# Padding rows written behind each expert's last token, and a reordered front, in a convolution, attention and mixture-of-experts kernel

**Profiler page.** One profiled execution on the slowest core, in us unless ns is written; L12 is line 12 of the kernel. 1 busy time (PEld: TensorE's weight loads), 2 busy tenths in 40 slices (PEclk: granted clock), 3 DMA queues, 4 the chain that ended last, 5 costly groups with the idle time before them and its releaser, 6 DMA issues.

```text
span 473.2 us, 12499 instructions
## 1 busy us (share of the span) xinstructions
PE 457.6 (97%) x4439; PEld 440.3 (93%) x4440; DVE 196.9 (42%) x549; ACT 158.0 (33%) x354; POOL 158.6 (34%) x379
## 2 busy tenths in 40 slices
PE   7989899899999999999999999999999999999997
PEld 6868688789999999999999999999999999999996
DVE  3757876657763233232332323233232332323233
ACT  2243565736651223222222322223232222322222
POOL 7141174353653123323232322323323232332321
PEclk9999999989999999999999999999999999999999
DMA  5999950000011114316111188581113498611103
GB/s 134 410 385 358 356 169 14 23 20 13 25 36 36 16 17 123 92 21 191 21 17 17 17 277 250 180 252 17 17 17 118 106 313 244 192 19 22 16 11 96
DMA packets 48250, 55.08 MB, mean 116 GB/s; under 512 B 4425, under 2 KB 42850, under 8 KB 47714
## 3 DMA queue, kind: packets, MB, share of 16 engines
q1 hardware_dynamic: 40618, 49.54, 31.7%
q0 software_dynamic: 6928, 4.82, 7.2%
q10 hardware_dynamic: 680, 0.39, 0.3%
HBM read 40.29 MB, written 14.45 MB: 116 GB/s over the span
## 4 chain that ended last, share of the span: by engine, by line
PE 90%; DVE 4%; DMA 2%; ACT 2%; issue 1%; SPq 0%; POOL 0%; POOLq 0%; DVEq 0%; ACTq 0%
PE bank L1172 22%; PE lg L1165 16%; PE lg L1166 16%; PE bank L1166 6%; PE bank L1165 6%; PE bank L1210 3%; PE bank L1199 3%; PE bank L1200 2%; PE bank L1278 2%; PE lg L1235 2%; PE lg L1257 1%; PE bank L1113 1%; PE bank L1454 1%; PE bank L1151 1%; DMA xa<-in_x_dram 1%
## 5 line engine op out<-in xcount | busy, mean ns | idle before, releaser
L1165 PE MATMUL lg<-xT,wb 128*128 128x128 f32 x656 | 127.2, 276 | 0.7 <-issue 0.7
L1166 PE MATMUL lg<-xT,wb 128*128 128x128 f32 x656 | 126.9, 275 | 0.0
L580 ACT ACTIVATE silu<-lg 128x512 f32<-128x512 f32 x88 | 52.4, 597 | 221.2 <-PE lg L1166 221.2
L888 DVE TENSOR_TENSOR hid<-silu,lg 128x512 f32<-128x512 f32 x88 | 60.5, 688 | 129.3 <-ACT silu L580 129.1
L1172 PE MATMUL bank<-wb,hid 128*128 128x128 f32 (+1 forms) x902 | 107.4, 275 | 0.0
L1172 PEld LDWEIGHTS bank<-wb,hid 128*128 128x128 f32 (+1 forms) x902 | 103.9, 192 | 0.0
L1165 PEld LDWEIGHTS lg<-xT,wb 128*128 128x128 f32 x656 | 99.6, 192 | 1.2 <-issue 0.9
L1166 PEld LDWEIGHTS lg<-xT,wb 128*128 128x128 f32 x656 | 99.6, 192 | 0.0
L472 POOL DMA_INDIRECT sums_by_token<-yout,row_u x41 | 64.2, 1566 | 90.7 <-DVE yout L1045 90.7
L1045 DVE TENSOR_SCALAR yout<-bank,w_cur 128x128 f32<-128x128 f32 x41 | 14.4, 351 | 91.3 <-PE bank L1172 59.3
L1165 PE MATMUL bank<-xT,wb 128*128 128x128 f32 (+1 forms) x246 | 47.4, 274 | 0.0
(11 more groups left out here) (223 smaller groups left out, 544.3 us busy)
## 6 DMA issues: line engine op xcount, KB each, us to landing
wb<-in_L_ffn_w_dram SPq DMA_DIRECT2D x32, 682.5 KB
wb<-in_L_ffn_w_dram SPq DMA_DIRECT2D x16, 640.0 KB
rows_by_expert<-zk SPq DMA_DIRECT2D x4, 2080.0 KB, 15.0
xin<-rows_by_expert SPq DMA_DIRECT2D x42, 65.0 KB, 1.8
sb<-in_L_ffn_sw_dram SPq DMA_DIRECT2D x2, 682.5 KB
wb<-in_L_ffn_w_dram SPq DMA_DIRECT2D x16, 42.5 KB
sums_by_token<-yout,row_u POOLq DMA_INDIRECT x41, 3.3
sb<-in_L_ffn_sw_dram SPq DMA_DIRECT2D x1, 640.0 KB
```

The source lines that it names most:

```text
L580: return act.activation(silu[0:rows, chunks[0]:chunks[-1] + 1, :].rearrange("p k t -> p (k t)"), GA[k][0:rows, :], ACT.Silu)
L888: return dve.tensor_mul(hid[0:rows, lo:hi, :].rearrange("p k t -> p (k t)"), silu[0:rows, lo:hi, :].rearrange("p k t -> p (k t)"), GB[k][0 ...
L1165: pe.matmul(GA[k][0:rows, at:at + P], u1[:, c0:c0 + rows], rhs, start=True, stop=True)
L1166: ins = pe.matmul(GB[k][0:rows, at:at + P], u2[:, c0:c0 + rows], rhs, start=True, stop=True)
```

**Timings so far.**

| what | before |
|---|---|
| median of 3 runs | 474.92 us (473.3 to 475.01) |
| the profiled execution's own time | 475.01 us |
| span of that profile | 473.2 us |
| busy: TensorE, VectorE, ScalarE, GpSimd | 457.6, 196.9, 158.0, 158.6 us |
| mean granted TensorE clock | 0.996 |
| chain of waits: share of TensorE, VectorE, DMA, ScalarE | 90%, 4%, 2%, 2% |
| clears of `rows_by_expert` | 4 DMAs of 2080 KB, 15.0 us from issue to landing |
| DMA in all | 55.08 MB, mean 116 GB/s |
| table load on ScalarE at L626, tile 4 | starts at 84.47 us, takes 1.28 us |

**Computes.**

```python
x = x + conv_attention(group_norm(x))           # x: 4 x 128 x 16 x 16, sigmoid scores over 256 positions
t = to_tokens(x)                                # 4 x 256 x 128: 1024 tokens of 128
t = t + attention(layer_norm(t))                # 8 heads of 16, softmax over 256 keys
z = layer_norm(t)
# mixture of experts: E = 16, K = 4, hidden size 1365
gate_out = z @ gate_w + routing_bias            # 1024 x 16
top_v, top_i = jax.lax.top_k(gate_out, 4)
weights = softmax over the chosen four, 0 elsewhere
out = swiglu(z, sw1, sw2, sw3)                  # shared expert, every token
for e in range(16):
    out = out + swiglu(z, w1[e], w2[e], w3[e]) * weights[..., e:e+1]
x = from_tokens(t + out)                        # swiglu: (silu(z@w1) * (z@w2)) @ w3
```

**Modification.**

`rows_by_expert` isn't cleared any more. Each expert owns T + P = 1152 rows in it; once the totals are known, SyncE reads the first free row of an expert (`end_i`) and writes 128 padding rows from there, those of two experts before the scattered rows are complete, the others between the loads of the slots. `sums_by_token` is still cleared, from a memset of 1152 instead of 4160 columns. In the front, the two matmuls `busy(2, ...)` stand ahead of `prefixes(0)`; `values(3)` moves from tile 5 to the end of tile 4 on TensorE and VectorE, and the down projection of tile 5 ahead of `prefixes` and `logits`; at tile 4 the silu table is loaded before `norm_tile_T` and `queries_keys`. At the end, the sums of tiles 4 to 7 are one operation behind `shared_sum`.

```diff
-    xs = nc.dram_tensor("rows_by_expert", (E * T, C + 2), F32, kind="Internal").ap()
+    xs = nc.dram_tensor("rows_by_expert", (E * (T + P), C + 2), F32, kind="Internal").ap()
...
-        lane = sb("lane", [P, NT * TOPK], I32)
+        lane = sb("lane", [P, 1], I32)
+        pads = sb("pads", [P, C + 2])
+        end_i = sb("end_i", [P, E], I32)
...
-        zeros = flat
+        SR = T + P
+        zeros = flat[:, 0:SR // P * C]
...
 sync:
-            sp.wait_ge(d_lane, 1)
-            for r0 in range(0, E * T, P * ZR):
-                r1 = min(r0 + P * ZR, E * T)
-                sp.dma_start(xs[r0:r1, :].rearrange("(p r) c -> p (r c)", p=P),
-                             zeros[:, 0:(r1 - r0) // P * (C + 2)]).then_inc(s_zero, 16)
-            sp.dma_start(ys.rearrange("(p r) c -> p r c", p=P), zeros.rearrange("p (r c) -> p r c", r=ZR)[:, 0:(P + T) // P, 0:C]).then_inc(s_zero, 16)
+            sp.wait_ge(g_zero, 1)
+            sp.dma_start(ys.rearrange("(p r) c -> p (r c)", p=P), zeros).then_inc(s_zero, 16)
...
+            def pad(e, landed=None):
+                end = sp.value_load(end_i[0:1, bass.ds(e, 1)], min_val=0, max_val=E * SR - P)
+                if landed is not None:
+                    sp.wait_ge(s_pad, landed)
+                    sp.reg_add(landed, landed, 16)
+                sp.dma_start(xs[bass.ds(end, P), :], pads[:]).then_inc(s_pad, 16)
+            sp.wait_ge(d_lane, 1)
+            sp.wait_ge(d_end, 1)
+            for e in range(2):
+                pad(e)
             sp.wait_ge(s_scat, 16 * NT * TOPK)
             sp.wait_ge(d_cnt, 1)
...
-            def load_slots(e):
+            def load_slots(e, next_pad=None):
                 n = slots_of(sp, e)
+                if isinstance(e, int):
+                    sp.wait_ge(s_pad, 16 * min(e + 2, E))
+                else:
+                    pad(next_pad, padded)
                 with sp.Fori(0, n) as j:
                     sp.wait_ge(g_free, free)
                     sp.reg_add(free, free, 1)
-                    sp.dma_start(xin[:], xs[bass.ds(e * T + j * P, P), :]).then_inc(s_xin, 16)
+                    sp.dma_start(xin[:], xs[bass.ds(e * SR + j * P, P), :]).then_inc(s_xin, 16)
+                if isinstance(e, int) and next_pad is not None:
+                    pad(next_pad)
                 return n
...
 scalar:
-                if i <= 4:
+                if i == 3:
+                    norm_tile_T(i - 1)
+                act.activation(table_out[:, 2 * i:2 * i + 1], group_mean[:, 0:1], ACT.Silu)
+                if i > 4:
+                    filler_silu(f)
+                if i > 3:
                     norm_tile_T(i - 1)
                 if i == 4:
                     queries_keys(3)
-                act.activation(table_out[:, 2 * i:2 * i + 1], group_mean[:, 0:1], ACT.Silu)
-                if i > 4:
-                    filler_silu(f)
-                    norm_tile_T(i - 1)
...
 vector:
-                elif i == 5:
-                    values(3)
-                    places(3)
-                    maxima(6)
-                    filler_sum(FFN_AT[4])
...
                 filler_hidden(f + 5)
+                if i == 4:
+                    values(3)
                 route(i - 1)
...
             dve.wait_ge(p_tot, 1)
+            dve.tensor_copy(end_i[:], TOT_P).then_inc(d_end, 1)
...
             output_sums(slice(0, NT // 2), 0)
-            output_sums(slice(NT // 2, NT - 1), 1)
             shared_sum(NT - 1)
             dve.wait_ge(d_acc, NT)
-            output_sums(slice(NT - 1, NT), 1)
+            output_sums(slice(NT // 2, NT), 1)
...
 tensor:
+            busy(2, bank[5])
             prefixes(0)
-            busy(2, bank[5])
...
-                elif i == 5:
-                    pe.wait_ge(d_t2, 5)
-                    values(3)
                 else:
+                    if i == 5:
+                        pe.wait_ge(d_V, 4)
                     filler_downs(FFN_AT[i - 1])
...
                 if i + 1 < NT:
                     logits(i + 1)
-                if i == 5:
-                    pe.wait_ge(d_V, 4)
-                    filler_downs(FFN_AT[4])
...
                 project(i)
                 filler_up(f + 5)
+                if i == 4:
+                    pe.wait_ge(d_t2, 5)
+                    values(3)
```

More of the change, by code:

```diff
@@ L171, in hybrid_block_kernel @@
         flat = zk[:].rearrange("p i k c -> p (i k c)")
-        zeros = flat
+        SR = T + P
+        zeros = flat[:, 0:SR // P * C]
         acc = flat[:, 0:NT * C].rearrange("p (i c) -> p i c", i=NT)
-        ZR = NT * TOPK
-        CLEARS = -(-E * T // (P * ZR)) + 1
         s_x = [sem(f"x_loaded{b}") for b in range(B)]
@@ L184, in hybrid_block_kernel @@
         s_scat = sem("rows_scattered")
+        s_pad = sem("rows_padded")
         s_xin = sem("slot_rows_loaded")
@@ L213, in hybrid_block_kernel @@
         d_t, d_ln, d_V = sem("dve_tok"), sem("dve_ln"), sem("dve_values")
+        d_end = sem("dve_last_rows")
         d_rf = sem("dve_rows_as_floats")
@@ L278, in _ @@
             sp.reg_mov(free, 1)
-            def load_slots(e):
+            padded = sp.alloc_register("sp_padded")
+            sp.reg_mov(padded, 64)
+            def load_slots(e, next_pad=None):
                 n = slots_of(sp, e)
+                if isinstance(e, int):
+                    sp.wait_ge(s_pad, 16 * min(e + 2, E))
+                else:
+                    pad(next_pad, padded)
                 with sp.Fori(0, n) as j:
@@ L284, in load_slots @@
                     sp.reg_add(free, free, 1)
-                    sp.dma_start(xin[:], xs[bass.ds(e * T + j * P, P), :]).then_inc(s_xin, 16)
-                return n
-            sp.reg_mov(past, load_slots(0))
-            sp.reg_mov(latest, load_slots(1))
+                    sp.dma_start(xin[:], xs[bass.ds(e * SR + j * P, P), :]).then_inc(s_xin, 16)
+                if isinstance(e, int) and next_pad is not None:
+                    pad(next_pad)
+                return n
+            sp.reg_mov(past, load_slots(0, 2))
+            sp.reg_mov(latest, load_slots(1, 3))
             with sp.Fori(0, E // WBUFS - 1) as q:
                 for buf in range(WBUFS):
-                    n = load_slots(q * WBUFS + (buf + 2))
+                    n = load_slots(q * WBUFS + (buf + 2), q * WBUFS + (buf + 4))
                     sp.wait_ge(d_y, past)
@@ L346, in _ @@
             select(ident[:], [[-1, P]], 0, 1, ALU.not_equal, 1.0).then_inc(g_const, 1)
-            pool.iota(lane[:], pattern=[[1, ZR]], base=0, channel_multiplier=ZR)
+            pool.iota(lane[:], pattern=[[1, 1]], base=0, channel_multiplier=1)
+            pool.memset(pads[:], 0.0)
             pool.memset(zeros, 0.0).then_inc(g_zero, 1)
@@ L411, in _ @@
             for e in range(E):
-                pool.memset(seen[:, 0, e:e + 1], float(e * T // P))
+                pool.memset(seen[:, 0, e:e + 1], float(e * SR // P))
             for e in range(E):
-                pool.memset(row_base[:, e:e + 1], float(e * T))
+                pool.memset(row_base[:, e:e + 1], float(e * SR))
             for j in range(NT):
@@ L423, in _ @@
             pool.tensor_tensor(slot_steps[:], slot_steps[:], row_base[:].unsqueeze(2).broadcast_to([P, E, NT]), ALU.add).then_inc(g_const, 1)
-            pool.wait_ge(s_zero, 16 * CLEARS)
+            pool.wait_ge(s_zero, 16)
             norm_tile(0)
@@ L564, in rows_copied @@
                 act.wait_ge(d_z, i + 1)
-                act.wait_ge(s_zero, 16 * CLEARS)
+                act.wait_ge(s_zero, 16)
                 act.copy(zk[:, i, :, 0:C], z[:, i, :].unsqueeze(1).broadcast_to([P, TOPK, C])).then_inc(a_zk, 1)
@@ L710, in _ @@
             dve.wait_ge(g_zero, 1)
-            link(dve.tensor_scalar(lane[:], lane[:], P - 1, None, ALU.bitwise_and))
-            dve.tensor_copy(zeros.rearrange("p (r c) -> p r c", r=ZR)[:, :, C], lane[:]).then_inc(d_lane, 1)
+            dve.tensor_copy(pads[:, C:C + 1], lane[:]).then_inc(d_lane, 1)
             group_normed(0)
@@ L946, in _ @@
             route(0)
-            dve.wait_ge(s_zero, 16 * CLEARS)
+            dve.wait_ge(s_zero, 16)
             dve.wait_ge(g_const, 5)
@@ L1493, in _ @@
             for b in range(B):
-                pe.wait_ge(d_fin, 1 if b < B // 2 else 3)
+                pe.wait_ge(d_fin, 1 if b < B // 2 else 2)
                 for t in range(TPB):
```

**Forecast.** The prediction took TensorE to bound the kernel. Gains of 0.5 + 0.7 + 0.9 + 1.0 + 0.1 = 3.2 us, with 0.2 us charged for the stores, led to 471.9 us, range 469.9 to 474.6.

**Effect.** New time over old: 0.9919, so faster.

The kernel after takes 471.3 us (median of 13 runs, 470.23 to 472.77) against 474.97 us for the kernel before (13 runs, 473.3 to 476.94). The ratio is 0.9919, with a 95% interval of 0.9903 to 0.9935.

What follows compares the result with a forecast made beforehand.

Steps and rivals of the forecast that it cites:

- No wait of TensorE ends on a DMA, so the clears bring nearly nothing.: Whole kernel: removing the 8.5 MB of clears and shortening the memset should bring nearly nothing by itself.
- The stores of padding rows: Expert loop: 16 added stores of 65 KB should hide behind up projections; charged 0.2 us.
- the strongest way to a slower kernel: Expert loop: stores delay an expert's first rows, 5.6 us less 3.2 gained, 477.3 us; chance 0.07 of slower by over 0.5%.
- 6 us of up projections: Expert loop: work each xin load has ahead of it per slot of some 7.4 us, against 1.8 us to land.
- Two fillers ahead of the first prefix sum: Front: two filler matmuls cover the first prefix sum's wait for the experts seen, about 0.5 us of 1.3.
- The silu table of tile 4 loaded while ScalarE is idle: Front, tile 4: loading it while ScalarE waits for the projections takes 0.7 us away before the next filler matmuls.
- The waits at tile 5, covered by the down projection: Front, tile 5: waits of 0.8 and 0.5 us covered, less 0.4 us waiting for the residual: 0.9 us net.
- The clock behind tile 5: Front, behind tile 5: clock of 0.77 over 6 us loses about 1.4 us of work; 1.0 us expected back.
- The merged last sum: End of the kernel: the merged last sum starts when its DMA lands, gaining 0.1 us.

Runs made afterwards that it cites:

- the kernels with fillers: The kernel before with five or four added matmuls of 128 columns (results never read) in TensorE's two waits at tile 5: 476.73 and 476.83 us.

**Why the prediction was right, but for the size of one term.**

**The cause of the gain.** The main cause is the new order in the front. It closes short waits of TensorE at tiles 4 and 5 and so keeps its clock at the upper level behind tile 5. With all moves of the order and the clears kept, the kernel took 471.21 us, as much as with the whole change (471.3), and with the padding alone 475.6 against 475.01. What each part is worth is seen in one stretch of the profiles, from the second logits of tile 4 to those of tile 6:

| kernel | us | granted clock, 96 to 102 us |
|---|---|---|
| before | 31.98 | 0.77 |
| before, with the padding alone | 31.95 | 0.74 |
| before, with five matmuls nobody needs in the waits of tile 5 | 30.36 | 1.00 |
| before, with the move at tile 5 alone | 29.43 | 1.00 |
| after, with the move at tile 5 put back | 29.68 | 1.00 |
| before, with all moves of the order | 28.74 | 1.00 |
| after | 28.74 | 1.00 |

The clock is worth 1.62 us (five matmuls against before), the move at tile 5 another 0.94 (28.74 against 29.68), and the other moves 0.69 (28.74 against 29.43). But the clock is won only once, and either set of moves wins it: by itself the move at tile 5 took off 2.55 us, the other moves without it 2.30, and all together 3.24. In whole times, the move at tile 5 alone gave 472.35 us against 475.74 (ratio 0.9936, interval 0.9912 to 0.9961), and putting it back into the kernel after gave 473.51 us. Both differences are enlarged by chance: some executions come about 1.9 us late out of their first steps, as the last section shows, and they fell unevenly on the kernels. Between executions that start alike, as far as their times tell, the differences are about 2.6 and 0.9 us.

**"No wait of TensorE ends on a DMA, so the clears bring nearly nothing."** Right. With the padding alone the kernel took 475.6 us against 475.01 (ratio 1.0012, interval 0.999 to 1.0034), although 7.5 MB fewer were written.

**The stores of padding rows.** The forecast charged 0.2 us, and named them as the strongest way to a slower kernel, by 14 waits of 0.4 us. They land 4.0 us after issue, but no wait of TensorE in the kernel after ends on a DMA. The expert loop took 0.1 to 0.6 us longer in the three profiles of kernels with them (312.64, 312.96 and 313.08 us, against 312.52 to 312.56 in the five without). The same three won 0.2 to 0.6 us just ahead of the loop: from the first transpose of xin to the first up projection they took 1.13 to 1.21 us, the others 1.42 to 1.71. Why is not shown. The forecast also gave each load of xin 6 us of up projections to hide behind; the timeline before has 5.0 us (153.54 to 158.54), which is still far above the 1.8 that the load takes.

**Two fillers ahead of the first prefix sum, to cover its wait: 0.5 us.** Measured 0.53: the way from the first values of the convolution to the logits of tile 3 fell from 44.23 to 43.70 us.

**The silu table of tile 4 loaded while ScalarE is idle: 0.7 us.** Right: TensorE's wait of 0.7 us for `hs` has gone, and the last filler projection of tile 4 comes 0.7 us earlier, measured from the logits of that tile (14.91 and 14.22 us).

**The waits at tile 5, covered by the down projection: 0.9 us net.** Right: 0.84 + 0.53 us went, and 0.47 for the residual came.

**The clock behind tile 5: 1.0 us back.** The mechanism was right, the size too small. The forecast read 1.4 us of lost work from the clock of 0.77 over 6 us, and discounted it to 1.0 without a reason. It left out the four microseconds ahead, where the clock was 0.91; they add about 0.4, so that the windows give 1.7 us (an estimate, at half speed for the missing share). The timelines of the kernel before and of the one with the two waits filled show 0.60 us on the logits (1.75 and 1.15) and 1.01 on the down projection (3.73 and 2.72), 1.61 in all, and the stretch became 1.62 us shorter. This term missed by 0.6 us, which is the difference between the forecast of 471.9 us and the measured 471.3.

The forecast tied this term to the waits at tile 5 alone, and there the runs show more. With the move at tile 5 put back into the kernel after, these waits were there and the clock stayed at 1.00; in the kernels with fillers and in the one with the move at tile 5 alone, the wait of 0.7 us at tile 4 was there and the clock stayed at 1.00 too. It fell only in the two profiles (before, padding alone) that have both. And not in each execution: of the 40 executions of the kernel before that ran beside the experiments, 36 have a mean clock of 0.994 to 0.996 and four have 1.000. Those four took 473.2 to 473.5 us, and the 24 quickest of the others 474.6 to 475.4, some 1.5 us more. This prices the dip a second time, with no edit to the kernel.

**The merged last sum: 0.1 us.** Not seen: from the last down projection to the last transposes it is 3.75 us before and 3.74 after. The merged addition takes 0.69 us.

**The profiles hide part of the gain.** Their spans differ by 2.2 us, while the medians differ by 3.7. The profiled execution of the kernel after came 1.88 us late out of its first 17 us, as the last section tells. The kernel with the new order and the clears, whose profile starts only 0.20 us later than the one before, has a span of 469.3 us, 3.9 less than before.

**What to carry to other kernels.**

Where one engine is the bound, don't look at how much traffic or memset a change removes, but at the list of what its waits end on: 7.5 MB of writes were free here, and three waits of TensorE of 0.5 to 0.8 us each were worth over 3 us, about half of it in the clock behind them. Price a gap on TensorE as the gap plus the slower work behind it, read from the granted clock in all windows that are below 1.00 and from the same matmuls' length at both levels. Count that second part once: here two moves could each win it, and their single gains added up to more than the gain of both (2.55 + 2.30 against 3.24 us). And compare executions that start alike before a difference of 1 or 2 us is read from a few of them. Closing gaps with dummy matmuls keeps the clock up, but it is no substitute for moving real work in: with five of them the instructions grew from 12499 to 12519, and the kernels with them were no faster (476.73 us against 475.01).

**What the runs showed of the hardware.**

**TensorE's pace at the start varies between executions.** At the start of the kernel, the same six instructions of fillers and four of queries, in the timeline before:

```profile
7.88 0.94 PE L1076 MATMUL bank<-ident 128*128 128x128 f32 x6
...
9.12 1.13 PE L1095 MATMUL bank<-gn,wqT 128*125 128x256 f32 x4 [0.30 <-DVE gn L705]
```

And after:

```profile
8.24 1.65 PE L1092 MATMUL bank<-ident 128*128 128x128 f32 x6
9.68 1.91 PE L1111 MATMUL bank<-gn,wqT 128*125 128x256 f32 x4
```

0.94 against 1.65 us and 1.13 against 1.91, and the first values of the convolution came 1.88 us later. The lengths look like those of a lower clock that lasts longer in this execution. The profile's granted clock doesn't show it, though; the windows of the first 12 us, before and then after, both have 1.00:

```profile
0.00:12.00 12.00, 8.63 (x43) 7.67 (x45) 4.88 (x20) 2.65 (x6) 9.39 (x24) 1.00 0.56 133
```

```profile
0.00:12.00 12.00, 9.03 (x36) 8.24 (x38) 3.26 (x17) 1.86 (x4) 7.00 (x25) 1.00 0.49 128
```

So that it is the clock is argued from the lengths, not shown. Of the eight profiles of this study three show it (16.5 to 16.7 us against 14.5 to 15.0), one of them of a kernel that keeps the clears, while the profile of the padding alone doesn't. So it isn't the change, and it fits that 3 of the 13 executions of the kernel after took 472.7 to 472.8 us and the other ten 470.2 to 471.8, and that 4 of the 13 of the kernel before took 476.5 to 476.9 and the other nine 473.3 to 475.4. The Trainium skill says the same in "TensorE: Matmul & The Clock Gate", Part 1, under "What's actually happening": how many matmuls of a kernel run slow at the start varies from run to run. The lengths in the profiles agree.

**A fetch of instructions may hold up a data DMA.** The profile counts 16 packets and 0.26 MB on the instruction queue q8, which is 16 KB each. In the two kernels with matmuls filled in, such a packet fell between the two groups of data of the last scatter, which landed after 3.72 and 3.53 us. In the six other profiles the packet came behind the data, and the scatter landed after 2.3 to 2.4 us. The Trainium skill, "Runtime: NRT & Kernel Launch", "Instruction fetch mechanics", has a sequencer fetch its instructions in blocks of 16 KiB through a DMA queue of its own, at a cost that is mostly hidden. The size of the packets agrees. Here the cost seems not to have been hidden: the scatter came 1.1 to 1.3 us late where its data was what the bounding engine waited for next. That the two go together in all eight profiles is a coincidence of times, not proof.

**A memset on GpSimd held up a small copy of VectorE.** While the memset of 4160 columns ran, VectorE's first copy of two columns took 0.86 us, and 0.17 with the memset of 1152 columns, which had ended by then. The operation behind it took 0.78 and 0.15. First the timeline of the kernel before, then that of the kernel with the padding alone:

```profile
5.71 0.86 DVE L691 COPY gsum<-gmv 128x2 f32<-128x2 f32 x1
5.79 0.78 DVE L692 TENSOR_TENSOR gsum<-gmv 128x2 f32<-128x2 f32 x1
```

```profile
5.60 0.17 DVE L710 COPY gsum<-gmv 128x2 f32<-128x2 f32 x1
5.67 0.15 DVE L711 TENSOR_TENSOR gsum<-gmv 128x2 f32<-128x2 f32 x1
```

The page "SBUF — State Buffer" of the Trainium skill, under "Who interferes with whom", says that VectorE and GpSimd share a pair of ports that one of them holds for a whole instruction, and that a copy can need it. The trace agrees, and the copy ended when the memset did (6.6 and 6.5 us). On the path it was worth about 0.24 us, which the profile of the padding alone shows at the first values of the convolution.
